# Another order of the lead-in on ScalarE, TensorE and VectorE, and eleven unread matmuls of the identity on TensorE, in a gated top-2 expert kernel

## Chip, cores and metric

The kernel runs on one core of one Trainium2 chip. The metric is device microseconds (us) of one execution; lower is better. The engines are called PE (TensorE), DVE (VectorE), ACT (ScalarE), POOL (GpSimd) and SP (SyncE); every one runs its own instructions in program order and meets the others at semaphores.

## What is computed

Sixty-four sequences of 64 tokens with 256 features pass through a linear layer whose weights are picked by category, then through a mixture of 8 linear experts of which each token uses the best two, and are added to the input:

```python
y      = einsum('bti,bio->bto', x, W[cat]) + b[cat][:, None, :]     # 64 x 64 x 256
logits = einsum('btd,ed->bte', y, gate_w)                           # 8 experts
top_val, top_idx = top_k(logits, 2)
top_w  = softmax(top_val, axis=-1)
y_all  = einsum('btd,edm->btem', y, We)                             # We: 8 x 256 x 256
out    = x + sum(take_along_axis(y_all, top_idx[..., None], 2) * top_w[..., None], 2)
```

All is float32.

## The kernel before

The 4096 tokens are 32 tiles of 128 (two sequences each). Two tiles are a group. The first two tiles are worked as steps of their own (step 0 and step 1); from then on a step is a group. A step passes through these functions, and each names its own engine's instruction:

- `turn` (PE, L458) transposes x into `ps_turn`; `x_copy` (ACT, L237) copies it to `x_turn`.
- `cond` (PE, L471) multiplies it by the picked weights `w_sb`; `h_copy` (ACT, L244) copies the result to `h_tok`.
- `back` (PE, L483) transposes `h_tok` into `ps_back`; `cond_sum` (DVE, L325) adds the bias and gives `h_f`.
- `h_high` (ACT, L253) rounds `h_f` to a high part `h_hi`, and `first_low` (DVE, L333, step 0) or `h_low` (POOL, L215, all later steps) forms the rest, `h_lo`.
- `experts(u, bank)` (PE, L502) multiplies tile u by the gate and the experts in five PSUM banks; each bank takes six matmuls, high by high, high by low and low by high for two halves of the features. Bank 0 holds the gate and expert 0 (264 columns), banks 1 to 3 two experts each (512 columns), bank 4 the last expert (256).
- `top_values` (DVE, L340), `exp_second` (ACT, L260) and some seven small DVE instructions make the two weights of a token; `add_expert` (DVE, L392) then adds the eight experts one after another into `acc`, which SP stores.

The expert weights arrive in `we_f`. `we_high(n)` (ACT, L266) rounds those of bank n to `we_hi`, `we_low(n)` (DVE, L399) subtracts to give `we_lo`. `experts(0, n)` waits for `we_low(n)`, `experts(1, 0)` for the first `add_expert`.

SP issues nearly all loads, in the order of the code: a load of picked weights (`load_w`, L152) first reads its category into a register. ACT issues the small inputs, one of the picked weights (L228) and the first expert's weights (L230). Nothing but the order of the code and the semaphores decides what comes when; the lead-in is the stretch until tile 1 enters `experts`, and it is written out by hand on every engine.

Of the kernel before, what the change touches and what calls it, by code (L numbers as in the profile page):

```python
# [10 lines left out]
ACT = mybir.ActivationFunctionType  # L11

P = 128
# [5 lines left out]
def build(nc, x, cat, W, bias, gate, We, out):  # L19
    B, T, D = x.shape  # L20
    C = W.shape[0]
# [18 lines left out]
    with ctx:  # L40
        def sb(name, shape, dt=F32):
            return ctx.enter_context(nc.sbuf_tensor(name, shape, dt))
# [4 lines left out]
        def sem(name):  # L47
            return ctx.enter_context(nc.semaphore(name))

        ident = sb("ident", [P, P])  # L50
        iota_e = sb("iota_e", [P, E])
        iota_c = sb("iota_c", [C, 1])
# [91 lines left out]
        @block.sync  # L144
        def _(sp):
            def load_x(u):
                sp.dma_start(x_sb[:, u % XRING, :], x_t[u]).then_inc(x_in[u % XRING], 16)

            def load_w(g, t, b):
                at = (g * G + t) * BT + b  # L150
                c = sp.value_load(cats[0:1, at:at + 1], min_val=0, max_val=C - 1)
                sp.dma_start(w_sb[:, g % WRING, t, b], W[bass.ds(c, 1)].rearrange("a (k p) o -> p (a k) o", p=P)  # L152
                             ).then_inc(w_in[g % WRING][t], 16)

            def load_group(g):
                for t in range(G):
                    for b in range(BT):
                        load_w(g, t, b)

            def load_we(n):  # L160
                for e in EXPERTS[n]:
                    sp.dma_start(we_f[:, :, e * D:(e + 1) * D], We[e].rearrange("(k p) m -> p k m", p=P)
                                 ).then_inc(we_in[n], 16)

            sp.dma_start(cats[:], cat.rearrange("(a b) -> a b", a=1)).then_inc(cats_in, 16)
            load_x(0)
            load_x(1)
            sp.wait_ge(cats_in, 16)
            load_w(0, 0, 0)
            load_we(1)  # L170
            load_w(0, 1, 0)
            load_we(2)
            load_w(0, 1, 1)
            load_we(3)
            load_we(4)
            load_x(2)
            load_x(3)
            load_group(1)
            for u in range(2 * G, 4 * G):
                load_x(u)  # L180
            load_group(2)
            for u in range(4 * G, XRING):
                load_x(u)
            for u in range(TILES):
                if u % G == 0 and u // G + WRING < GROUPS:

                    sp.wait_ge(conded, whole(u // G))
                    load_group(u // G + WRING)
                sp.wait_ge(added, (u + 1) * E)
                sp.dma_start(out_t[u], acc[:, u % RING, 1, :]).then_inc(stored[u % RING], 16)  # L190

                if u + XRING < TILES:
                    load_x(u + XRING)
            for j in range(RING):
                sp.wait_ge(stored[j], 16 * TILES // RING)
# [25 lines left out]
        @block.scalar  # L221
        def _(act):
            act.dma_start(cats_all[:], cat.partition_broadcast(C)).then_inc(small_in, 16)
            act.dma_start(bias_sb[:], bias).then_inc(small_in, 16)
            act.dma_start(gate_sb[:], gate).then_inc(small_in, 16)  # L225
            act.wait_ge(cats_in, 16)
            c = act.value_load(cats[0:1, 1:2], min_val=0, max_val=C - 1)  # L227
            act.dma_start(w_sb[:, 0, 0, 1], W[bass.ds(c, 1)].rearrange("a (k p) o -> p (a k) o", p=P)  # L228
                          ).then_inc(w_in[0][0], 16)
            act.dma_start(we_f[:, :, 0:D], We[0].rearrange("(k p) m -> p k m", p=P)).then_inc(we_in[0], 16)  # L230

            def x_copy(step):
                g, t = tiles_of(step)
                act.wait_ge(turned, step + 1)
                if step >= G:
                    act.wait_ge(conded, whole(g - 1))
                nc.scalar.activation(x_turn[:, t], ps_turn[:, t], ACT.Copy).then_inc(xturn_ok, 1)  # L237

            def h_copy(step):
                g, t = tiles_of(step)  # L240
                act.wait_ge(conded, step + 1)
                if step >= G:
                    act.wait_ge(backed, whole(g - 1))
                nc.scalar.activation(h_tok[:, t], ps_cond[:, t], ACT.Copy).then_inc(htok_ok, 1)  # L244

            def h_high(step):
                g, t = tiles_of(step)
                j = g % 2
                act.wait_ge(hf_ok, step + 1)
                if g >= 2:  # L250
                    act.wait_ge(banked, (g - 1) * G * (BANKS - 1))
                    act.wait_ge(hlo_ok, whole(g - 2))
                nc.scalar.activation(h_hi[:, j, t], h_f[:, t], ACT.Copy).then_inc(hhi_ok, 1)  # L253

            def exp_second(u):
                j = u % RING
                act.wait_ge(top_ok, u + 1)
                if u >= RING:
                    act.wait_ge(wt_ok, u - RING + 1)
                nc.scalar.activation(ex[:, j], top[:, j, 0:1], ACT.Exp, bias=top[:, j, 1:2],  # L260
                                     scale=-1.0).then_inc(ex_ok, 1)

            def we_high(n):
                act.wait_ge(we_in[n], 16 * len(EXPERTS[n]))
                cols = slice(EXPERTS[n][0] * D, (EXPERTS[n][-1] + 1) * D)
                nc.scalar.activation(we_hi[:, :, E + cols.start:E + cols.stop], we_f[:, :, cols],  # L266
                                     ACT.Copy).then_inc(wehi_ok, 1)

            x_copy(0)
            act.wait_ge(pre_pe, 1)  # L270
            nc.scalar.activation(gate_f[:], ps_exp[1][:, 0:K * E].rearrange("p (k e) -> p k e", k=K),
                                 ACT.Copy).then_inc(pre_copied, 1)
            act.wait_ge(pre_copied, 1)
            nc.scalar.activation(we_hi[:, :, 0:E], gate_f[:], ACT.Copy).then_inc(gatehi_ok, 1)
            act.wait_ge(pre_pe, 2)
            nc.scalar.activation(bias_t[:].rearrange("p n k b -> p k n b"),
                                 ps_exp[0][:, 0:K * B].rearrange("p (k n b) -> p k n b", k=K, b=BT),
                                 ACT.Copy).then_inc(pre_copied, 1)
            x_copy(1)
            we_high(0)  # L280
            we_high(1)
            h_copy(0)
            h_high(0)
            we_high(2)
            h_copy(1)
            we_high(3)
            h_high(1)
            exp_second(0)
            we_high(4)
            x_copy(whole(1) - 1)  # L290
            h_copy(whole(1) - 1)
            x_copy(whole(2) - 1)
            exp_second(1)
            h_high(whole(1) - 1)
            h_copy(whole(2) - 1)
            x_copy(whole(3) - 1)
            exp_second(2)
            for g in range(1, GROUPS):
                if g + 1 < GROUPS:
                    h_high(whole(g + 1) - 1)  # L300
                if g + 2 < GROUPS:
                    h_copy(whole(g + 2) - 1)
                if g + 3 < GROUPS:
                    x_copy(whole(g + 3) - 1)
                exp_second(g * G + 1)
                if g + 1 < GROUPS:
                    exp_second(g * G + 2)

        @block.vector
        def _(dve):  # L310
# [20 lines left out]
            def first_low():  # L331
                dve.wait_ge(hhi_ok, 1)
                nc.vector.tensor_tensor(h_lo[:, 0, 0:1], h_f[:, 0:1], h_hi[:, 0, 0:1].bitcast(F32),  # L333
                                        ALU.subtract).then_inc(hlo_ok, 1)
# [61 lines left out]
            def we_low(n):  # L396
# [6 lines left out]
            dve.wait_ge(gatehi_ok, 1)  # L403
            nc.vector.tensor_tensor(we_lo[:, :, 0:E], gate_f[:], we_hi[:, :, 0:E].bitcast(F32),
                                    ALU.subtract).then_inc(gatelo_ok, 1)
            we_low(0)
            we_low(1)
            cond_sum(0)
            first_low()
            we_low(2)  # L410
            cond_sum(1)
            we_low(3)
# [36 lines left out]
        def _(pe):  # L449
# [36 lines left out]
            def experts(u, bank):  # L486
# [16 lines left out]
                                                start=(n == 1), stop=(n == 3 * K))  # L503
                last.then_inc(banked if bank else gated, 1)

            pe.wait_ge(ident_ok, 1)
            turn(0)
            pe.wait_ge(small_in, 16 * 3)
            for k in range(K):
# [4 lines left out]
            for k in range(K):  # L514
                last = nc.tensor.matmul(ps_exp[0][:, k * B:(k + 1) * B], bias_sb[:, k * P:(k + 1) * P], onehot_c[:],
                                        start=True, stop=True)
            last.then_inc(pre_pe, 1)
            turn(1)
            cond(0)
            back(0)  # L520
            pe.wait_ge(pre_copied, 2)
            experts(0, 0)
            cond(1)
# [45 lines left out]
```

## Time and profile before

| | us |
|---|---|
| median of 3 runs | 247.65 |
| lowest to highest | 247.45 to 247.86 |
| the profiled execution's own time | 248.39 |
| its span in the trace | 246.3 |

| engine | busy us | share of the span |
|---|---|---|
| PE | 234.1 | 95% |
| DVE | 174.2 | 71% |
| ACT | 41.6 | 17% |
| POOL | 21.5 | 9% |

The profile is one execution, and its time is 2.09 us more than its span: that part lies outside the instructions. Matmuls overlap one another, so the distance between two starts tells their rate better than the duration of one. An operation in float32 whose operands aren't of the rounded type is recorded as two passes (the four records of L515 are two calls, the eight of L471 in one step four).

### The profile page before, as it was taken

The numbers are of one execution on the slowest core, as the hardware profiler recorded it, in microseconds if no ns is written. First come the engines' busy times: TensorE is split into PE (matmuls) and PEld (weight loads), VectorE is DVE, ScalarE is ACT, GpSimd is POOL, SyncE is SP. The second block draws the span as 40 slices with busy tenths as digits, with TensorE's granted clock in tenths as the row PEclk, the third lists the DMA queues.
The fourth block names the chain that finished last, engine by engine and source line by source line (L and its number), as shares of the span: only waits on it lengthen the run. The fifth ranks groups of instructions, "written<-read, shape, count | busy, mean of one in ns | idle before, by whom it ended". The sixth has DMA issues, their size and how long they took to land.

```text
span 246.3 us, 4377 instructions
## 1 busy us (share of the span) xinstructions
PE 234.1 (95%) x1350; PEld 188.6 (77%) x1350; DVE 174.2 (71%) x602; ACT 41.6 (17%) x92; POOL 21.5 (9%) x24
## 2 busy tenths in 40 slices
PE   3498999999999999999999999999999999999994
PEld 2166767878788787878878787887878787888883
DVE  0327656867958586885858687685868679589885
ACT  3432232030020203011020302002020300201000
POOL 1001022020020202002020200102020100202000
PEclk9999999999999999999999999999999999999999
DMA  5997714415253442515253351515233150000001
GB/s 154 362 328 224 229 36 118 141 49 164 66 143 94 128 132 76 158 46 157 78 153 106 91 148 62 170 44 169 68 106 107 35 160 24 21 21 21 23 24 43
DMA packets 28936, 27.59 MB, mean 112 GB/s; under 512 B 2250, under 2 KB 28914, under 8 KB 28914
## 3 DMA queue, kind: packets, MB, share of 16 engines
q1 hardware_dynamic: 28258, 26.75, 35.6%
q10 hardware_dynamic: 656, 0.57, 0.7%
q8 instruction: 11, 0.18, 0.3%
q14 instruction: 11, 0.09, 0.1%
HBM read 23.12 MB, written 4.19 MB: 111 GB/s over the span
## 4 chain that ended last, share of the span: by engine, by line
PE 89%; DVE 3%; DMA 2%; issue 2%; ACT 1%; ACTq 1%; POOL 1%; DVEq 0%
PE ps_exp L502 71%; PE ps_cond L471 11%; PE ps_turn L458 3%; PE ps_back L483 3%; DMA we_f<-We_dram 2%; DVE acc L392 2%; ACT we_hi L266 1%; DVE we_lo L399 1%; POOL h_lo L215 1%; DVE h_f L325 0%; ACTq L227 0%; ACT h_hi L253 0%; ACT x_turn L237 0%; ACTq L225 0%; ACTq L228 0%
## 5 line engine op out<-in xcount | busy, mean ns | idle before, releaser
L392 DVE SCALAR_TENSOR_TENSOR acc<-ps_exp,wt,acc 128x256 f32<-128x256 f32 x224 | 107.2, 479 | 44.8 <-PE ps_exp L502 40.9
L502 PE MATMUL ps_exp<-we_hi,h_hi 128*128 128x512 f32 (+2 forms) x320 | 115.0, 359 | 3.0 <-issue 1.6
L502 PE MATMUL ps_exp<-we_lo,h_hi 128*128 128x512 f32 (+2 forms) x320 | 112.9, 353 | 0.0
L502 PE MATMUL ps_exp<-we_hi,h_lo 128*128 128x512 f32 (+2 forms) x320 | 112.4, 351 | 0.0
L502 PEld LDWEIGHTS ps_exp<-we_hi,h_hi 128*128 128x128 f32 x320 | 60.7, 190 | 13.8 <-issue 4.6
L502 PEld LDWEIGHTS ps_exp<-we_hi,h_lo 128*128 128x128 f32 x320 | 61.0, 191 | 8.8
L502 PEld LDWEIGHTS ps_exp<-we_lo,h_hi 128*128 128x128 f32 x320 | 60.8, 190 | 8.3
L215 POOL TENSOR_TENSOR h_lo<-h_f,h_hi 128x512 fp32r<-128x512 f32 (+1 forms) x16 | 20.6, 1287 | 202.9 <-ACT h_hi L253 202.9
L260 ACT ACTIVATE ex<-top 128x1 f32<-128x1 f32 x32 | 9.4, 295 | 142.2 <-DVE top L340 142.2
L471 PE MATMUL ps_cond<-w_sb,x_turn 128*64 128x256 f32 x256 | 33.2, 402 | 0.1
L471 PEld LDWEIGHTS ps_cond<-w_sb,x_turn 128*64 128x64 f32 x256 | 17.5, 141 | 10.4 <-issue 3.8
L253 ACT ACTIVATE h_hi<-h_f 128x512 fp32r<-128x512 f32 (+1 forms) x17 | 10.3, 607 | 40.0 <-DVE h_f L325 40.0
L392 DVE SCALAR_TENSOR_TENSOR acc<-ps_exp,wt,x_sb 128x256 f32<-128x256 f32 x32 | 15.3, 480 | 0.6
L458 PE MATMUL ps_turn<-ident,x_sb 128*128 128x128 f32 x64 | 11.1, 295 | 4.0 <-DMA x_sb<-x_dram 3.6
L325 DVE TENSOR_TENSOR h_f<-ps_back,bias_t 128x512 f32<-128x512 f32 (+1 forms) x17 | 11.1, 652 | 4.9 <-PE ps_back L483 4.9
L458 PEld LDWEIGHTS ps_turn<-ident,x_sb 128*128 128x128 f32 x64 | 7.0, 144 | 9.6 <-issue 8.9
L483 PE MATMUL ps_back<-ident,h_tok 128*128 128x128 f32 x64 | 10.1, 278 | 2.0 <-ACT h_tok L244 2.0
L244 ACT ACTIVATE h_tok<-ps_cond 128x512 f32<-128x512 f32 (+1 forms) x17 | 9.5, 556 | 8.2 <-PE ps_cond L471 8.2
L483 PEld LDWEIGHTS ps_back<-ident,h_tok 128*128 128x128 f32 x64 | 7.6, 145 | 3.2 <-ACT h_tok L244 2.8
L237 ACT ACTIVATE x_turn<-ps_turn 128x512 f32<-128x512 f32 (+1 forms) x17 | 9.6, 565 | 0.3 <-PE ps_turn L458 0.3
L340 DVE MAX8 top<-ps_exp 128x8 f32<-128x8 f32 x32 | 5.6, 174 | 5.5 <-PE ps_exp L502 5.5
L375 DVE TENSOR_SCALAR wt<-both,inv 128x8 f32<-128x8 f32 x32 | 7.4, 231 | 1.2
(30 smaller groups left out, 60.7 us busy)
## 6 DMA issues: line engine op xcount, KB each, us to landing
w_sb<-W_dram SPq DMA_DIRECT2D x63, 256.0 KB, 3.0
x_sb<-x_dram SPq DMA_DIRECT2D x32, 128.0 KB, 2.2
out_dram<-acc SPq DMA_DIRECT2D x32, 128.0 KB, 1.7
we_f<-We_dram SPq DMA_DIRECT2D x7, 256.0 KB, 4.7
w_sb<-W_dram ACTq DMA_DIRECT2D x1, 256.0 KB, 3.4
we_f<-We_dram ACTq DMA_DIRECT2D x1, 256.0 KB, 5.1
bias_sb<-bias_dram ACTq DMA_DIRECT2D x1, 32.0 KB
cats_all<-cat_dram ACTq DMA_DIRECT2D x1, 8.0 KB
```

The source lines that it names most:

```text
L215: nc.gpsimd.tensor_tensor(h_lo[:, j, t], h_f[:, t], h_hi[:, j, t].bitcast(F32), ALU.subtract).then_inc(hlo_ok, 1)
L237: nc.scalar.activation(x_turn[:, t], ps_turn[:, t], ACT.Copy).then_inc(xturn_ok, 1)
L244: nc.scalar.activation(h_tok[:, t], ps_cond[:, t], ACT.Copy).then_inc(htok_ok, 1)
L253: nc.scalar.activation(h_hi[:, j, t], h_f[:, t], ACT.Copy).then_inc(hhi_ok, 1)
L260: nc.scalar.activation(ex[:, j], top[:, j, 0:1], ACT.Exp, bias=top[:, j, 1:2], scale=-1.0).then_inc(ex_ok, 1)
L325: nc.vector.tensor_tensor(h_f[:, t].rearrange("p g k (b t) -> p (g k b) t", b=BT), ps_back[:, t].rearrange("p g k (b t) -> p (g k b) t", b ...
L375: nc.vector.tensor_scalar(wt[:, j], both[:, j], inv[:, j], None, ALU.mult).then_inc(wt_ok, 1)
L392: nc.vector.scalar_tensor_tensor(out=acc[:, j, e % 2, :], in0=ps_exp[bank][:, at:at + D], scalar=wt[:, j, e:e + 1], in1=before, op0=ALU.mu ...
L458: last = nc.tensor.transpose(ps_turn[:, n, k], x_sb[:, u % XRING, k * P:(k + 1) * P], ident[:])
L471: last = nc.tensor.matmul(ps_cond[b * T:(b + 1) * T, n, :], x_turn[:, n, k, b * T:(b + 1) * T], w_sb[:, g % WRING, n, b, k], start=(k == 0 ...
L483: last = nc.tensor.transpose(ps_back[:, n, k], h_tok[:, n, k * P:(k + 1) * P], ident[:])
L502: last = nc.tensor.matmul(ps_exp[bank][:, 0:width], h[:, j, t, k, :], w[:, k, cols], start=(n == 1), stop=(n == 3 * K))
```

## The change

It does five things.

1. ACT no longer issues the load of the second picked weight of tile 0; SP does, right behind the first one. ACT issues one `ACTIVATE` of one column instead, into a new tile `settled` that nobody reads, ahead of the load of the first expert.
2. On ACT `h_copy(0)` comes ahead of `x_copy(1)`, and `h_high(0)` ahead of `we_high(1)`.
3. On DVE `cond_sum(0)` comes ahead of `we_low(0)`, and `first_low` ahead of `we_low(1)`.
4. On PE `cond(0)` comes ahead of `turn(1)`.
5. PE gets eleven float32 matmuls of the 128 by 128 identity with itself, written to the last expert bank, which nobody reads before it is written anew: 4 ahead of `turn(0)`, 1 ahead of `cond(0)`, 1 ahead of `back(0)`, 5 behind it.

```diff
+        settled = sb("settled", [P, 1])
...
             load_w(0, 0, 0)
+            load_w(0, 0, 1)
             load_we(1)
...
-            act.wait_ge(cats_in, 16)
-            c = act.value_load(cats[0:1, 1:2], min_val=0, max_val=C - 1)
-            act.dma_start(w_sb[:, 0, 0, 1], W[bass.ds(c, 1)].rearrange("a (k p) o -> p (a k) o", p=P)
-                          ).then_inc(w_in[0][0], 16)
+
+            act.wait_ge(filled, 3)
+            nc.scalar.activation(settled[:], iota_e[:, 0:1], ACT.Copy)
             act.dma_start(we_f[:, :, 0:D], We[0].rearrange("(k p) m -> p k m", p=P)).then_inc(we_in[0], 16)
...
+            h_copy(0)
             x_copy(1)
             we_high(0)
+            h_high(0)
             we_high(1)
-            h_copy(0)
-            h_high(0)
...
+            cond_sum(0)
             we_low(0)
+            first_low()
             we_low(1)
-            cond_sum(0)
-            first_low()
...
+            def keep_busy(times):
+
+                for _ in range(times):
+                    nc.tensor.matmul(ps_exp[BANKS - 1][:, 0:P], ident[:], ident[:], start=True, stop=True)
+
             pe.wait_ge(ident_ok, 1)
+            keep_busy(4)
             turn(0)
...
             last.then_inc(pre_pe, 1)
+            keep_busy(1)
+            cond(0)
             turn(1)
-            cond(0)
+            keep_busy(1)
             back(0)
+            keep_busy(5)
             pe.wait_ge(pre_copied, 2)
             experts(0, 0)
```

On PE, from the small transposes of the gate (`ps_exp1`) to the first bank, the kernel before has these rows:

```order
L515 MATMUL ps_exp0<-onehot_c,bias_sb 128x64
L458 MATMUL ps_turn<-ident,x_sb 128x128 [waits x_in1,xturn_ok]
L458 MATMUL ps_turn<-ident,x_sb 128x128
L471 MATMUL ps_cond<-w_sb,x_turn 64x256 [waits w_in0_0,xturn_ok]
L471 MATMUL ps_cond<-w_sb,x_turn 64x256 x3
L483 MATMUL ps_back<-ident,h_tok 128x128 [waits htok_ok]
L483 MATMUL ps_back<-ident,h_tok 128x128
L502 MATMUL ps_exp0<-we_hi,h_hi 128x264 [waits gatelo_ok,welo_ok0,hlo_ok,pre_copied]
```

The changed kernel has, at the same place on PE (`ps_exp4<-ident` are the unread matmuls):

```order
L522 MATMUL ps_exp0<-onehot_c,bias_sb 128x64
L510 MATMUL ps_exp4<-ident 128x128
L472 MATMUL ps_cond<-w_sb,x_turn 64x256 [waits w_in0_0,xturn_ok]
L472 MATMUL ps_cond<-w_sb,x_turn 64x256 x3
L459 MATMUL ps_turn<-ident,x_sb 128x128 [waits x_in1,xturn_ok]
L459 MATMUL ps_turn<-ident,x_sb 128x128
L510 MATMUL ps_exp4<-ident 128x128
L484 MATMUL ps_back<-ident,h_tok 128x128 [waits htok_ok]
L484 MATMUL ps_back<-ident,h_tok 128x128
L510 MATMUL ps_exp4<-ident 128x128 x5
L503 MATMUL ps_exp0<-we_hi,h_hi 128x264 [waits gatelo_ok,welo_ok0,hlo_ok,pre_copied]
```

`cond` of step 0 has passed the transposes of tile 1, and seven of the unread matmuls fill the places around them; the other four stand at the very start, ahead of the first `ps_turn`.

On ACT, from the third load to the rounding of bank 2, the kernel before has (without the reads of the register):

```order
L225 DMA gate_sb<-gate_dram 8x256
...
L228 DMA w_sb<-W_dram 128x2x256
L230 DMA we_f<-We_dram 128x2x256
L237 ACT_TABLE_LOAD
L237 ACTIVATE x_turn<-ps_turn 128x256 [waits turned]
...
L237 ACTIVATE x_turn<-ps_turn 128x256 [waits turned]
L266 ACTIVATE we_hi<-we_f 128x2x256 [waits we_in0]
L266 ACTIVATE we_hi<-we_f 128x2x512 [waits we_in1]
L244 ACTIVATE h_tok<-ps_cond 128x256 [waits conded]
L253 ACTIVATE h_hi<-h_f 128x256 [waits hf_ok]
```

The changed kernel has on ACT in that stretch:

```order
L227 DMA gate_sb<-gate_dram 8x256
L230 ACT_TABLE_LOAD
L230 ACTIVATE settled<-iota_e 128x1 [waits filled]
L231 DMA we_f<-We_dram 128x2x256
L238 ACTIVATE x_turn<-ps_turn 128x256 [waits turned]
...
L245 ACTIVATE h_tok<-ps_cond 128x256 [waits conded]
L238 ACTIVATE x_turn<-ps_turn 128x256 [waits turned]
L267 ACTIVATE we_hi<-we_f 128x2x256 [waits we_in0]
L254 ACTIVATE h_hi<-h_f 128x256 [waits hf_ok]
L267 ACTIVATE we_hi<-we_f 128x2x512 [waits we_in1]
```

The load of the function table now stands ahead of the load of the first expert, and the copies of step 0 stand ahead of the roundings of banks 0 and 1.

On DVE, from the rest of the gate to the rounding rest of bank 2, before and then changed:

```order
L404 TENSOR_TENSOR we_lo<-gate_f,we_hi 128x2x8 [waits gatehi_ok]
L399 TENSOR_TENSOR we_lo<-we_f,we_hi 128x2x256 [waits wehi_ok]
L399 TENSOR_TENSOR we_lo<-we_f,we_hi 128x2x512 [waits wehi_ok]
L325 TENSOR_TENSOR h_f<-ps_back,bias_t 128x256 [waits pre_copied,backed]
L333 TENSOR_TENSOR h_lo<-h_f,h_hi 128x256 [waits hhi_ok]
```

```order
L405 TENSOR_TENSOR we_lo<-gate_f,we_hi 128x2x8 [waits gatehi_ok]
L326 TENSOR_TENSOR h_f<-ps_back,bias_t 128x256 [waits pre_copied,backed]
L400 TENSOR_TENSOR we_lo<-we_f,we_hi 128x2x256 [waits wehi_ok]
L334 TENSOR_TENSOR h_lo<-h_f,h_hi 128x256 [waits hhi_ok]
L400 TENSOR_TENSOR we_lo<-we_f,we_hi 128x2x512 [waits wehi_ok] x2
```

`h_f` and `h_lo` of step 0 have moved up by two and by one of the subtractions.

## Rows read from the trace of the kernel before

**Rows 1.** Stretches: length, busy time of each engine, granted clock, DMA share, GB/s.

```profile
12.92:18.70 5.78, 5.78 (x19) 3.93 (x20) 1.22 (x1) 1.71 (x3) 0.00 (x0) 1.00 0.96 320
23.85:35.38 11.53, 11.20 (x74) 8.10 (x74) 7.34 (x23) 2.96 (x6) 1.28 (x1) 1.00 0.54 159
35.38:242.00 206.62, 206.62 (x1211) 169.79 (x1212) 156.37 (x554) 29.84 (x69) 18.13 (x14) 1.00 0.31 93
```

**Rows 2.** PE in order of time: start, us, line, operation, count, idle before.

```profile
3.57 0.66 PE L458 MATMUL ps_turn<-ident,x_sb 128*128 128x128 f32 x2 [3.57 <-DMA x_sb<-x_dram]
...
4.40 1.09 PE L515 MATMUL ps_exp<-onehot_c,bias_sb 32*128 32x64 f32 x4
...
5.87 0.69 PE L458 MATMUL ps_turn<-ident,x_sb 128*128 128x128 f32 x2 [0.38 <-ACT x_turn L237]
6.67 1.97 PE L471 MATMUL ps_cond<-w_sb,x_turn 128*64 128x256 f32 x8
10.64 0.69 PE L483 MATMUL ps_back<-ident,h_tok 128*128 128x128 f32 x2 [2.00 <-ACT h_tok L244]
12.92 0.56 PE L502 MATMUL ps_exp<-we_hi,h_hi 128*128 128x264 f32 x1 [1.59 <-issue]
...
14.51 1.97 PE L471 MATMUL ps_cond<-w_sb,x_turn 128*64 128x256 f32 x8
...
18.28 0.63 PE L502 MATMUL ps_exp<-we_lo,h_hi 128*128 128x512 f32 x1
18.71 0.50 PE L502 MATMUL ps_exp<-we_hi,h_lo 128*128 128x512 f32 x1
...
19.73 0.39 PE L502 MATMUL ps_exp<-we_hi,h_lo 128*128 128x512 f32 x1
19.96 0.40 PE L502 MATMUL ps_exp<-we_hi,h_hi 128*128 128x512 f32 x1
...
23.85 0.36 PE L502 MATMUL ps_exp<-we_hi,h_hi 128*128 128x264 f32 x1 [1.11 <-DVE acc L392]
```

**Rows 3.** ACT in order of time, its DMA issues (ACTq) too.

```profile
3.61 0.49 ACTq L230 DMA_DIRECT2D we_f<-We_dram  x1
4.13 1.28 ACT L237 ACT_TABLE_LOAD   x1 [4.13 <-issue]
...
8.74 1.58 ACT L266 ACTIVATE we_hi<-we_f 128x512 fp32r<-128x512 f32 x2 [1.76 <-DMA we_f<-We_dram]
10.22 0.36 ACT L244 ACTIVATE h_tok<-ps_cond 128x256 f32<-128x256 f32 x1
11.94 0.42 ACT L253 ACTIVATE h_hi<-h_f 128x256 fp32r<-128x256 f32 x1 [1.36 <-DVE h_f L325]
12.26 1.04 ACT L266 ACTIVATE we_hi<-we_f 128x1024 fp32r<-128x1024 f32 x1
```

**Rows 4.** DVE and the last of POOL's set-up in order of time.

```profile
1.35 0.29 POOL L205 TENSOR_SCALAR_AFFINE_SELECT ident<-ident 128x128 f32<-128x128 f32 x1 [0.15 <-POOL iota_c L202]
...
12.39 0.43 DVE L333 TENSOR_TENSOR h_lo<-h_f,h_hi 128x256 fp32r<-128x256 f32 x1 [0.48 <-ACT h_hi L253]
13.34 1.22 DVE L399 TENSOR_TENSOR we_lo<-we_f,we_hi 128x1024 fp32r<-128x1024 f32 x1 [0.52 <-ACT we_hi L266]
19.46 0.42 DVE L325 TENSOR_TENSOR h_f<-ps_back,bias_t 128x256 f32<-128x256 f32 x1 [4.90 <-PE ps_back L483]
```

**Rows 5.** SP's DMA issues in order of time.

```profile
3.02 0.42 SPq L152 DMA_DIRECT2D w_sb<-W_dram  x1
...
7.82 1.49 SPq L162 DMA_DIRECT2D we_f<-We_dram  x3
...
11.05 3.83 SPq L152 DMA_DIRECT2D w_sb<-W_dram  x4
```

**Rows 6.** Issue to landing in the first 30 us, of w_sb and of we_f.

```profile
DMA to landing us min/median/max: 2.8/3.3/4.4
...
DMA to landing us min/median/max: 3.7/4.7/5.1
```

## The prediction, made before the changed kernel had run

> **What bounds the kernel now.** Read the stretches first [rows 1]. From 35.38 us until 242 PE is busy in all of 206.62 us: nothing but PE's own work sets the pace there, and the change leaves that work as it is. What can be won or lost lies ahead of it. Follow PE through the lead-in next [rows 2]. It sits idle until x lands at 3.57, again for 2.00 us ahead of back(0) at 10.64, for 1.59 us ahead of the first bank at 12.92, and for 1.11 us ahead of tile 1's first bank at 23.85. The stretch from 23.85 to 35.38 is a fixed chain of PE, DVE, ACT and POOL behind that last start (PE has 11.20 us of work in 11.53), so a lead-in that ends earlier moves the end of the kernel by the same amount.
>
> Then look at the rate of PE. The granted clock reads 1.00 in every stretch [rows 1], so it doesn't show what the starts do: two 512-column matmuls start 0.43 us apart at 18.28 and 18.71, and 0.23 us apart at 19.73 and 19.96 [rows 2]. 512 columns in 0.43 us are the level of 1.2 GHz, in 0.23 us that of 2.4 (with a small cost for each). So PE worked at the lower level for its first 15 us and rose just after 18.71; as that matmul's duration of 0.50 lies between 0.63 before it and 0.39 after, I put the rise at 18.9. Before it PE had worked without a pause from 12.92 [rows 1], 6.0 us. The earlier stretch, 3.57 to 8.64 with one pause of 0.38 us [rows 2], did not raise it.
>
> **The point to follow** is the addition h_f of step 1, at 19.46 [rows 4]. DVE waited 4.90 us for it, and behind it come the last subtractions, the weights of tile 0, its first addition and PE's start at 23.85: 4.39 us of DVE and ACT work that the change leaves alone. What h_f of step 1 gains, the kernel gains.
>
> **The change part by part.** *The load moved to SP.* SP issues it behind the first one. Four such issues take 3.83 us [rows 5]; at 0.39 each the three reads of a register between them take 0.76 each. So it is issued at 3.02 + 0.42 + 0.76 = 4.20. It lands 2.8 to 4.4 us later [rows 6], at 7.0 to 8.6; little is queued ahead of it, and I take 3.0, so 7.2. cond(0), which needs it, started at 6.67 [rows 2]: 0.5 later now. Everything behind it on SP is issued 1.15 us later. The last of the weights of bank 3, the second of the three issues from 7.82 on [rows 5], goes from 8.3 to 9.5 and lands at 14.6 at the latest (5.1, [rows 6]); its rounding starts at about 14.4 to 14.9 in the account below, so it is just hidden. The weights of cond(1), issued at 8.5 now, land by 12.9 at the latest, and cond(1) starts after 12.8.
>
> *The table load* of 1.28 us stood at 4.13 and held the first copy until 5.4 [rows 3]. It moves to about 2.3 and ends ahead of the first transposes of x. It would be worth 1 us to turn(1) before; now cond(0) waits for the load until 7.2, so it gives nothing but cover for that wait. The load of the first expert is issued between 2.3 (if the queue doesn't stop for the table) and 4.3 (if it does; it was 3.61) and lands by 9.4, ahead of its use at 9.95. No cost at either end.
>
> *The four unread matmuls at the start.* Two passes each. L515, whose stationary side has 128 columns too, shows four passes in 1.09 us, the last of them 0.42 long, so 0.22 a pass [rows 2] (0.11 at the higher level). Eight passes from 1.7, when the identity is ready [rows 4], to 3.5: x lands at 3.57. At most 0.1 us of delay, hidden by the wait until 7.2. The one ahead of cond(0) is hidden likewise.
>
> *The reordering of step 0.* cond(0) runs 7.2 to 9.2 (1.97). turn(1) and one unread matmul are issued behind it and end their issue at 9.7; h_copy(0), no longer behind two roundings, ends at 9.6 (it ended at 10.58 before [rows 3]). back(0) starts at 9.7 and ends at 10.4; it started at 10.64 before. h_f 10.4 to 10.8. ACT meanwhile copies x of tile 1 and rounds bank 0 (9.95 to 10.55), then h_hi 10.85 to 11.3. DVE subtracts bank 0 (0.69 of work) to 11.5 and h_lo (0.43, [rows 4]) to 11.95. So bank 0 could start at 12.0 in place of 12.92. The roundings of bank 1 end at 12.3 and 13.55, those of bank 2 at 13.35 and 14.8: before bank 1 and 2 want them.
>
> *The five unread matmuls behind back(0).* Ten passes of 0.22 from 10.15: issued until 12.35. They fill the wait for h_lo and overrun it by 0.4. Bounds: at 0.11 a pass they cost nothing, at 0.36 (load and pass not overlapped) they end at 13.8. I take 0.22, the row of the nearest kind. Bank 0 starts at 12.4: 0.5 of the gain is left.
>
> *The clock.* From 7.2 on PE now has work without a pause: cond(0), turn(1), one unread, back(0), five unread, bank 0. If it takes 6.0 us of such work, as from 12.92 to 18.9, it rises at 13.2 instead of 18.9. Bank 0 then takes 12.4 to 13.5 (it took 1.59 at the lower level, 12.92 to 14.51), cond(1) to 14.4 (half of its 1.9), bank 1 six matmuls of 0.23. Its last matmul starts at 15.65 where it started at 18.71; h_f followed that by 0.75, and by some 0.7 at the higher level: 16.35.
>
> The sum: 19.46 - 16.35 = **3.1 us**. By its parts: 0.5 from the earlier start of bank 0 and 2.6 from the raised clock (0.5 in bank 0, 0.9 in cond(1), 1.1 in bank 1, 0.1 in back(1)). 248.39 - 3.1 = 245.3 for a profiled execution. The median of the runs lies 0.74 under the profiled one; nothing in the sum touches that, so I carry it whole: **244.6**.
>
> The Trainium skill bears on the moment of the rise. In "TensorE: Matmul & The Clock Gate", section "What's actually happening", it says that the moment isn't tied to the kernel's first matmul and moves from run to run, and that a kernel is not to be fitted to one count of slow matmuls. By it the 6.0 us is one draw, and the rise could come 1 or 2 us to either side, worth half of that in time: 243.6 to 245.6 around my value. The trace has a single rise and can't show that. The same section holds the ramp for worth under 1% of a kernel; by that alone the gain would end below 2.5 us, at 245.2, between my value and the half-way case below.
>
> **Rivals.**
>
> *Half-way.* Unread matmuls and transposes are short passes behind long loads of weights; if they don't count as work like the banks do, the clock rises about half-way. Say at 15.5: bank 0 and cond(1) stay slow until then and end at 15.7 instead of 14.4, h_f of step 1 comes at 17.5: a gain of 2.0, 246.4 profiled, 245.7 as a median. For it speaks that 3.57 to 8.64, full of just such short passes, raised nothing.
>
> *Early.* With the four at the start PE works from 1.75 to 5.7 without a pause, and the clock might rise there and outlast the 1.5 us of waiting. cond(0) then ends at 8.2, back(0) at 9.0, but the rounding of bank 0 waits for its load until 9.4, h_lo is ready at 11.0, bank 0 starts there, bank 1 behind the loads of cond(1) at 12.9, and h_f of step 1 at 14.8: a gain of 4.6, 243.8 profiled, 243.1 as a median. Against it: 5.07 us of work with a short pause didn't do it before.
>
> *Only the order.* The unread matmuls do nothing to the clock, which rises as late behind bank 0 as before. Then everything is as before from bank 0 on, 0 to 0.5 us earlier: 247.2 to 247.7 as a median.
>
> *Slower.* The unread matmuls don't raise the clock and stand in the way. It needs the moved load to land late: at the worst landing of 4.4 us cond(0) starts at 8.6, ends at 10.6, back(0) is issued at 11.1 and the ten passes run to 13.8. Bank 0 starts 0.9 us later than the 12.92 of before: 248.55 as a median. It decides from a landing later than 7.7 on, where bank 0 is no longer earlier, and only if the clock stays low as long as before.
>
> **How the numbers follow.** The forecast, 244.6, has 0.60: every wait in it has rows, and the cover from 7.2 to 12.4 is closed. Early has 0.08, half-way 0.16, only the order 0.11, slower 0.05. The range goes from 243.1, the early case, to 246.4, the half-way case without the 0.74 of the profiled run. It leaves out "only the order" and "slower", 0.16, and takes in a clock 2 us to either side and a load that lands 0.8 us late. A measurement can tell some 0.2% here, 0.5 us. The first three cases are faster, 0.84, and a little of "only the order" too: 0.85. Same 0.10, slower 0.05.
>
> **What would show it.** In the profile after: cond(0) starts near 7.2 and waits for a load; no pause of PE over 0.2 us from there to bank 0; bank 0 starts near 12.4; matmuls of bank 1 start 0.23 us apart, not 0.43; h_f of step 1 near 16.4, tile 1's first bank near 20.7, with the pause of 1.1 us still ahead of it; the start at 35.38 moved to 32.3. I would be wrong if the starts in bank 1 are 0.43 apart, if a rounding or a load of the banks is late where the clock no longer hides it, or if PE finds new waits behind 32 us, since the loads of the groups are issued 1.15 us later while their use comes 3.1 earlier.

## The result and the profile after

| | before | after |
|---|---|---|
| median of 5 runs, us | 247.45 | 245.80 |
| lowest to highest | 246.90 to 247.86 | 245.61 to 246.29 |
| the profiled execution's own time | 248.39 | 245.61 |
| its span | 246.3 | 243.8 |

The ratio of after to before is 0.9935, 95% interval 0.9906 to 0.9964: the kernel is 1.65 us faster by the medians. The two profiled executions lie 2.78 us apart. That difference of more than one microsecond between two ways to read one change is the main lesson below.

The changed kernel's PE in order of time, to set beside [rows 2] (columns as there):

```profile
1.70 2.08 PE L510 MATMUL ps_exp<-ident 128*128 128x128 f32 x8 [1.70 <-POOL ident L207]
3.57 0.64 PE L459 MATMUL ps_turn<-ident,x_sb 128*128 128x128 f32 x2
...
5.39 0.80 PE L510 MATMUL ps_exp<-ident 128*128 128x128 f32 x2
7.74 1.97 PE L472 MATMUL ps_cond<-w_sb,x_turn 128*64 128x256 f32 x8 [1.56 <-DMA w_sb<-W_dram]
9.65 0.69 PE L459 MATMUL ps_turn<-ident,x_sb 128*128 128x128 f32 x2
10.13 0.64 PE L510 MATMUL ps_exp<-ident 128*128 128x128 f32 x2
10.55 0.63 PE L484 MATMUL ps_back<-ident,h_tok 128*128 128x128 f32 x2
10.98 1.53 PE L510 MATMUL ps_exp<-ident 128*128 128x128 f32 x10
12.69 0.36 PE L503 MATMUL ps_exp<-we_hi,h_hi 128*128 128x264 f32 x1 [0.17 <-DVE h_lo L334]
...
13.58 1.08 PE L472 MATMUL ps_cond<-w_sb,x_turn 128*64 128x256 f32 x8
...
15.64 0.40 PE L503 MATMUL ps_exp<-we_lo,h_hi 128*128 128x512 f32 x1
15.87 0.40 PE L503 MATMUL ps_exp<-we_hi,h_lo 128*128 128x512 f32 x1
...
20.90 0.36 PE L503 MATMUL ps_exp<-we_hi,h_hi 128*128 128x264 f32 x1 [1.11 <-DVE acc L393]
```

PE has a pause of 1.56 us, for a load, ahead of cond(0), and is then busy but for 0.17 us until bank 0. cond(1) takes 1.08 us where it took 1.97, and bank 1's matmuls start 0.23 us apart: the level of 2.4 GHz. Ten passes behind back(0) take 1.53 us from start to end; at the lower level such ten took 2.34 (a second execution, below). From that I estimate the rise within them, near 11.6 us, against 18.9 in the kernel before. Ahead of tile 1 stands the same pause of 1.11 us.

The changed kernel's ACT and its DMA issues, beside [rows 3]:

```profile
2.25 1.28 ACT L230 ACT_TABLE_LOAD   x1 [2.25 <-issue]
2.31 0.40 ACTq L231 DMA_DIRECT2D we_f<-We_dram  x1
...
9.75 0.39 ACT L245 ACTIVATE h_tok<-ps_cond 128x256 f32<-128x256 f32 x1 [3.97 <-PE ps_cond L472]
...
10.65 0.62 ACT L267 ACTIVATE we_hi<-we_f 128x512 fp32r<-128x512 f32 x1
11.68 0.42 ACT L254 ACTIVATE h_hi<-h_f 128x256 fp32r<-128x256 f32 x1 [0.41 <-DVE h_f L326]
```

And its DVE, beside [rows 4]:

```profile
12.16 0.42 DVE L334 TENSOR_TENSOR h_lo<-h_f,h_hi 128x256 fp32r<-128x256 f32 x1
...
16.52 0.42 DVE L326 TENSOR_TENSOR h_f<-ps_back,bias_t 128x256 f32<-128x256 f32 x1 [1.08 <-PE ps_back L484]
```

h_copy(0) now starts right behind cond(0) and waits for nothing else. h_f of step 1, the point to follow, came at 19.46 and comes at 16.52, 2.94 us earlier.

The chain of work that ended last says what the early part hangs on (start, duration, what):

```profile
3.01 0.42 SPq L153
3.47 0.28 SPq L152
3.78 0.16 SPq L152
4.20 3.40 DMA w_sb<-W_dram
...
7.74 1.97 PE ps_cond L472 x8
```

Before, the chain ran through the first expert's weights. Now it runs through the load that was moved to SP: issued at 4.20, landed 3.40 us later.

The 2.94 us arrive nearly whole. SP's last store is issued at 244.17 before:

```profile
244.17 0.33 SPq L190 DMA_DIRECT2D out_dram<-acc  x1
```

and at 241.31 after, 2.86 us earlier:

```profile
241.31 0.33 SPq L192 DMA_DIRECT2D out_dram<-acc  x1
```

The spans differ by 2.5, since this last store took some 0.4 us longer to land, and what lies outside the span is 1.81 us in place of 2.09. Behind the lead-in the pace is the same: tile 1's first bank starts at 20.90 for 23.85, and the start at 35.38 comes at 32.44, 2.94 us earlier, which leaves 11.54 us between the two where there were 11.53.

### The profile page after: what moved, and what is told of

It reads as the page before. It is cut to its first block, busy times and chain, and to the rows that moved or that the text cites. A ratio compares the mean times of both kernels' runs of the same rounds, so it can differ in the third digit from the quotient of the medians.

```text
span 243.8 us, 4419 instructions
## 1 busy us (share of the span) xinstructions
PE 235.5 (97%) x1372; PEld 191.3 (78%) x1372; DVE 174.2 (71%) x602; ACT 42.0 (17%) x93; POOL 21.5 (9%) x24
## 4 chain that ended last, share of the span: by engine, by line
PE 90%; DVE 4%; DMA 1%; issue 1%; SPq 1%; ACT 1%; POOL 1%; DVEq 0%
PE ps_exp L503 71%; PE ps_cond L472 12%; PE ps_turn L459 3%; PE ps_back L484 3%; DVE acc L393 2%; DMA w_sb<-W_dram 1%; DVE we_lo L400 1%; DVE h_f L326 1%; POOL h_lo L217 1%; SPq L152 0%; SPq L148 0%; ACT h_hi L254 0%; ACT x_turn L238 0%; SPq L153 0%; DVE both L365 0%
## 5 line engine op out<-in xcount | busy, mean ns | idle before, releaser
L472 PE MATMUL ps_cond<-w_sb,x_turn 128*64 128x256 f32 x256 | 32.3, 394 | 1.6 <-DMA w_sb<-W_dram 1.6
L472 PEld LDWEIGHTS ps_cond<-w_sb,x_turn 128*64 128x64 f32 x256 | 17.2, 139 | 11.4 <-issue 4.5
```

Source lines behind the costliest of these rows:

```text
L472: last = nc.tensor.matmul(ps_cond[b * T:(b + 1) * T, n, :], x_turn[:, n, k, b * T:(b + 1) * T], w_sb[:, g % WRING, n, b, k], start=(k == 0 ...
```

## The experiments

Twelve experiments ran, three of them repeats without an edit, in three groups that each shared a chip and its runs of the kernel before (median 247.30 of 27 runs, 247.37 of 11, 247.52 of 29). A ratio is to those runs; medians of different groups come from different chips.

### Which edit does it: four kernels

**Order only.** All `keep_busy` calls are taken out of the changed kernel:

```diff
-            keep_busy(4)
             turn(0)
...
-            keep_busy(1)
             cond(0)
             turn(1)
-            keep_busy(1)
             back(0)
-            keep_busy(5)
```

> The changed kernel without its eleven unread matmuls; everything else as changed. Theory (the raised clock is most of the gain): the clock rises late, after bank 0, starts in bank 1 are 0.43 us apart again, bank 0 starts near 12.6 us (at 12.69 with the unread ones), and 0.2 to 0.7 us of the 1.65 us that separate the medians are left: 246.8 to 247.3. Rival (the order of the copies is the gain): 245.6 to 246.2, as the changed kernel.

Measured: 246.61 us (245.07 to 247.42, 12 runs), ratio 0.9964 (0.9941 to 0.9986). Its PE:

```profile
8.07 1.98 PE L472 MATMUL ps_cond<-w_sb,x_turn 128*64 128x256 f32 x8 [2.62 <-DMA w_sb<-W_dram]
...
12.77 0.56 PE L503 MATMUL ps_exp<-we_hi,h_hi 128*128 128x264 f32 x1 [1.56 <-DVE h_lo L334]
...
16.26 0.67 PE L503 MATMUL ps_exp<-we_hi,h_hi 128*128 128x512 f32 x1
16.77 0.39 PE L503 MATMUL ps_exp<-we_lo,h_hi 128*128 128x512 f32 x1
```

Bank 0 starts where it does with the unread matmuls, but at the lower level, and the clock rises in the first matmul of bank 1. The median lies between the two ranges, 0.2 below the theory's and 0.4 above the rival's. What is left of the change here, the three orders with the moved load and the moved table load, gives about 0.7 us; the unread matmuls give the other 0.8. The rival, that the order is the whole gain, isn't borne out by the medians, but the runs overlap: three of the twelve took 245.07 to 245.55, as little as the changed kernel. By the table further down, a time so low means an early h_f of step 1, so without the unread matmuls too it can come early; it does so less often.

**Unread only.** The kernel before with the eleven unread matmuls:

```diff
+            keep_busy(4)
             turn(0)
...
+            keep_busy(1)
             turn(1)
             cond(0)
+            keep_busy(1)
             back(0)
+            keep_busy(5)
```

> The kernel before with the eleven unread matmuls alone, 4 ahead of turn(0), 1 ahead of turn(1), 1 ahead of back(0), 5 behind it; loads and orders as before. Theory (the clock is the gain): h_copy(0) still waits behind two roundings until 10.6 us, so PE has a pause of over 1 us between cond(0) and back(0), but works without one from 10.6 on (it did from 12.92): the clock rises 1 to 3 us earlier than in the kernel before, 246.2 to 247.0. Rival (the cover needs the new order, since the pause ahead of back(0) breaks the work): 247.3 to 247.7, as before.

Measured: 246.37 us (244.94 to 246.75, 10 runs), ratio 0.9956 (0.9938 to 0.9973), as the theory had it. PE still paused 0.81 us ahead of back(0), and the clock rose inside cond(1), near 15.1:

```profile
14.34 1.42 PE L471 MATMUL ps_cond<-w_sb,x_turn 128*64 128x256 f32 x8
```

Both halves of the change work alone, each for 0.7 to 0.9 us.

**The late six.** The changed kernel without the first five:

```diff
-            keep_busy(4)
             turn(0)
...
-            keep_busy(1)
             cond(0)
```

> The changed kernel without the first five unread matmuls (4 ahead of turn(0), 1 ahead of cond(0)); the six around back(0) stay. Theory (the cover from cond(0) on does it, the first five lie ahead of a wait of 1.5 us and do nothing): 245.6 to 246.0, as the changed kernel. Rival (the early work prepares the rise): the clock rises later and the time is 246.3 or more.

Measured: 245.57 us (245.07 to 246.68, 6 runs), ratio 0.9939 (0.9917 to 0.9962): as the changed kernel.

**The early five.** The changed kernel without the six around back(0):

```diff
             turn(1)
-            keep_busy(1)
             back(0)
-            keep_busy(5)
```

> The changed kernel with the first five unread matmuls only; the six around back(0) are left out. Theory (the cover around back(0) is what raises the clock early): bank 0 runs at the lower level, 246.5 to 247.3. Rival (six are not needed, work from 7.7 us on with short pauses is enough): 245.6 to 246.0.

Measured: 247.05 us (244.94 to 248.65, 12 runs), ratio 0.9972 (0.9941 to 1.0003). The slowest run stays out of the ratio, and without it the median is 246.69. No better than the order alone (246.61). Its profiled execution had bank 0 at 12.20, but the rise only near 18.1:

```profile
12.20 0.56 PE L503 MATMUL ps_exp<-we_hi,h_hi 128*128 128x264 f32 x1 [1.56 <-DVE h_lo L334]
...
17.99 0.45 PE L503 MATMUL ps_exp<-we_hi,h_lo 128*128 128x512 f32 x1
```

The two kernels together say that the six around back(0) carry the gain of the unread matmuls, and that no effect of the first five can be told.

### Is the rise a fixed moment: the kernel before, twice more

> The kernel before, unchanged, once more with a profile. Theory (the clock rises at a moment that differs from run to run, and the time follows): the rise comes elsewhere than at 18.9 us, between 16.3 and 19.7, and the span stands to 246.3 by half of the shift. Rival (a profiled run is 0.7 us slow and the rise is fixed): rise at 18.9 again and 248.4 us.

> The kernel before, unchanged, a third profile. As for the second: by the theory a third moment of the rise; by the rival the same 18.9.

Both are the kernel before with no edit. PE where the rate changes, first in the second profile, then in the third:

```profile
17.44 0.63 PE L502 MATMUL ps_exp<-we_hi,h_lo 128*128 128x512 f32 x1
17.86 0.47 PE L502 MATMUL ps_exp<-we_hi,h_hi 128*128 128x512 f32 x1
18.18 0.40 PE L502 MATMUL ps_exp<-we_lo,h_hi 128*128 128x512 f32 x1
```

```profile
17.62 0.52 PE L502 MATMUL ps_exp<-we_hi,h_lo 128*128 128x512 f32 x1
```

Placed as in the first profile, from where the duration lies between the two levels, the rise is near 18.0, and near 17.8 in the third; they took 247.96 and 247.90 us. With bank 0 at 12.92, 12.93 and 13.11, the three profiles of one kernel have the rise 6.0, 5.1 and 4.7 us after it. The fixed rise falls. The other half of the rival, that a profiled run is slow, does not fall by these two: both lie over the median of the runs beside them (247.37), by 0.59 and 0.53 us. Of the 67 runs of the kernel before in the three groups four took longer than the first profile's 248.39, so such times also come in other runs.

### Where the load belongs: three kernels

**Load on ACT.** The changed kernel with this load back on ACT, ahead of the table load:

```diff
             load_w(0, 0, 0)
-            load_w(0, 0, 1)
...
+            act.wait_ge(cats_in, 16)
+            c = act.value_load(cats[0:1, 1:2], min_val=0, max_val=C - 1)
+            act.dma_start(w_sb[:, 0, 0, 1], W[bass.ds(c, 1)].rearrange("a (k p) o -> p (a k) o", p=P)
+                          ).then_inc(w_in[0][0], 16)
             act.wait_ge(filled, 3)
```

> The changed kernel, but the load of the second picked weight stays on ACT, where it stood, ahead of the table load. Theory (cond(0) waits for that load alone, issued at 4.20 by SP and at 3.16 by ACT): cond(0) starts near 6.6 in place of 7.74, bank 0 by up to 1 us earlier, 245.0 to 245.4. Rival (the table load, now 1 us later, or the load of the first expert gives the time back): 245.6 to 246.0.

Measured: **244.43 us** (244.21 to 244.93, 6 runs), ratio 0.9883 (0.9850 to 0.9916), the best of this study together with its variant without `settled` below. Its PE:

```profile
6.80 1.98 PE L474 MATMUL ps_cond<-w_sb,x_turn 128*64 128x256 f32 x8 [0.62 <-DMA w_sb<-W_dram]
...
11.75 0.36 PE L505 MATMUL ps_exp<-we_hi,h_hi 128*128 128x264 f32 x1
```

cond(0), bank 0 and h_f of step 1 (15.58) all come 0.94 us earlier than in the changed kernel. The changed kernel's second execution, further down, has these three at 7.43, 12.66 and 16.74, so a part of the 0.94 is one draw of the late load. The gain by medians is 1.37, more than I expected; as the two medians come from different chips, take each from its own kernel before (2.94 against 1.65 and 1.72), and it is 1.2 to 1.3.

**Load on SP alone.** The kernel before with only this part of the change:

```diff
             load_w(0, 0, 0)
+            load_w(0, 0, 1)
...
-            act.wait_ge(cats_in, 16)
-            c = act.value_load(cats[0:1, 1:2], min_val=0, max_val=C - 1)
-            act.dma_start(w_sb[:, 0, 0, 1], W[bass.ds(c, 1)].rearrange("a (k p) o -> p (a k) o", p=P)
-                          ).then_inc(w_in[0][0], 16)
```

> The kernel before with one edit: the load of the second picked weight of tile 0 goes from ACT to SP, as in the change. Theory (the later load is hidden in the old order, as h_copy(0) waited behind two roundings until 10.2 us while cond(0) was done at 8.6): cond(0) starts near 7.7 and the time is as before, within 0.3 us. Rival (a later cond(0) costs what it is late, 1.1 us): 248.3 to 248.6.

Measured: 247.52 us (246.65 to 248.49, 12 runs), before 247.52, ratio 1.0014 (0.9996 to 1.0031). In its trace:

```profile
7.36 1.97 PE L468 MATMUL ps_cond<-w_sb,x_turn 128*64 128x256 f32 x8 [1.33 <-DMA w_sb<-W_dram]
10.69 0.69 PE L480 MATMUL ps_back<-ident,h_tok 128*128 128x128 f32 x2 [1.36 <-ACT h_tok L241]
```

cond(0) is 0.7 late, back(0) 0.05 (it was 10.64). ACT's load of the first expert goes out earlier by this edit too, at 2.24 where it was 3.61; the copy still had to wait, for the second rounding, until 10.27. In the old order the copy behind two roundings hid the late load; the new order took the cover away, and then the load costs 0.94 us in the two profiles set side by side above.

**Without the unread ACTIVATE.** The load on ACT, and no `settled`:

```diff
-            act.wait_ge(filled, 3)
-            nc.scalar.activation(settled[:], iota_e[:, 0:1], ACT.Copy)
```

> The changed kernel with the load of the second picked weight on ACT and without the unread ACTIVATE of one column, so that the table load comes behind the load of the first expert. Theory (cond(0) waits for the load until 6.8, the table load is hidden): the table load starts near 4.1, the first copy ends near 5.8, 244.2 to 244.7 as with it. Rival (the early table load is worth its 0.5 us): 244.9 or more.

Measured: 244.40 us (244.34 to 244.83, 6 runs), ratio 0.9892 (0.9871 to 0.9913). The table load stood at 4.14, the first copy ended at 5.82, cond(0) began at 6.74 behind its load. The early table load is worth nothing.

### More cover, less cover, and the change again

**Gap filled.** The changed kernel with five unread matmuls ahead of cond(0):

```diff
-            keep_busy(1)
+            keep_busy(5)
             cond(0)
```

> The changed kernel with five unread matmuls instead of one ahead of cond(0), so that PE works from 1.7 us on through the wait for the load. Theory (unbroken work raises the clock, and then it stays up): the clock is up before cond(0) ends, bank 0 starts near 12.0 us, 244.6 to 245.4. Rival (the unread matmuls count for little, what raises the clock is the work from cond(0) on): 245.6 to 246.0.

Measured: 245.43 us (244.73 to 245.55, 6 runs), ratio 0.9914 (0.9881 to 0.9947), between the two expectations. Its PE:

```profile
1.70 2.08 PE L510 MATMUL ps_exp<-ident 128*128 128x128 f32 x8 [1.70 <-POOL ident L207]
3.57 0.63 PE L459 MATMUL ps_turn<-ident,x_sb 128*128 128x128 f32 x2
4.14 0.38 PE L517 MATMUL ps_exp<-ident,gate_sb 8*128 8x8 f32 x2
4.37 1.09 PE L522 MATMUL ps_exp<-onehot_c,bias_sb 32*128 32x64 f32 x4
5.39 2.50 PE L510 MATMUL ps_exp<-ident 128*128 128x128 f32 x10
7.87 1.98 PE L472 MATMUL ps_cond<-w_sb,x_turn 128*64 128x256 f32 x8
9.78 0.48 PE L459 MATMUL ps_turn<-ident,x_sb 128*128 128x128 f32 x2
10.10 0.39 PE L510 MATMUL ps_exp<-ident 128*128 128x128 f32 x2
...
12.36 0.36 PE L503 MATMUL ps_exp<-we_hi,h_hi 128*128 128x264 f32 x1 [0.49 <-DVE h_lo L334]
```

PE has records without a pause from 1.70 on, yet cond(0) ran at the lower level to its end and the rise came only near 10.0, over 8 us after 1.70. The theory that unbroken work of any kind raises the clock falls by this. That the unread ones do nothing falls by the other kernels. How much they count is open.

**Order with the load on ACT, no unread matmuls.** The kernel with the load on ACT, its `keep_busy` calls taken out as in the first experiment.

> The changed kernel with the load of the second picked weight on ACT and without the eleven unread matmuls. Theory: bank 0 starts near 11.8 us as with the unread ones, but at the lower level; 0.9 to 1.6 us slower than the same kernel with them (244.43), 245.3 to 246.0. Rival (with the earlier start the clock rises in time by itself): 244.3 to 244.8.

Measured: 246.14 us (244.14 to 247.12, 12 runs), ratio 0.9944 (0.9915 to 0.9972). That is 0.1 slower than the theory's range. Bank 0 started at 11.40, earlier than expected, and the clock rose near 17.4:

```profile
17.19 0.54 PE L505 MATMUL ps_exp<-we_hi,h_lo 128*128 128x512 f32 x1
```

The unread matmuls are worth 1.7 us here by the medians, where it was 0.8 behind the late load, and the spread is 0.7 us with them (6 runs) and 3.0 without (12 runs). Two of the twelve, 244.14 and 244.24, are as fast as the best with them. Without the unread matmuls the load on ACT is worth less: 246.14 against 246.61, 0.5 us, or 0.7 with each taken from its own kernel before.

**The change once more.** No edit.

> The changed kernel, unchanged, on the same chip as the three kernels beside it. Theory (the measured gain is 1.65 us, and the profiled gain of 2.8 was a late rise of the clock in the profiled run of before): 1.5 to 2.0 us under the median of before. Rival (the medians were a draw): 2.5 us or more under it, as the two traces stand.

Measured: 245.80 us (245.15 to 247.30, 12 runs), ratio 0.9939 (0.9918 to 0.9960): 1.72 under its before. In this execution the ten passes stayed at the lower level:

```profile
7.43 1.98 PE L472 MATMUL ps_cond<-w_sb,x_turn 128*64 128x256 f32 x8 [1.25 <-DMA w_sb<-W_dram]
...
10.67 2.34 PE L510 MATMUL ps_exp<-ident 128*128 128x128 f32 x10
12.66 0.57 PE L503 MATMUL ps_exp<-we_hi,h_hi 128*128 128x264 f32 x1
...
13.21 0.28 PE L503 MATMUL ps_exp<-we_hi,h_lo 128*128 128x264 f32 x1
```

The rise came near 13.1, 1.5 us later than in the first profile, and the run took 0.14 us more (245.75).

### All fourteen profiled executions

Starts in us; the rise is an estimate from durations between the two levels (for the ten passes, from their total); the last column is the execution's own time less the start of h_f.

| kernel | cond(0) | bank 0 | rise | h_f of step 1 | own time | difference |
|---|---|---|---|---|---|---|
| before | 6.67 | 12.92 | 18.9 | 19.46 | 248.39 | 228.93 |
| before, second | 6.64 | 12.93 | 18.0 | 19.06 | 247.96 | 228.90 |
| before, third | 6.62 | 13.11 | 17.8 | 19.10 | 247.90 | 228.80 |
| load on SP alone | 7.36 | 12.97 | 16.6 | 18.45 | 247.45 | 229.00 |
| unread only | 6.75 | 12.74 | 15.1 | 17.59 | 246.55 | 228.96 |
| order only | 8.07 | 12.77 | 16.6 | 18.34 | 247.42 | 229.08 |
| early five | 7.51 | 12.20 | 18.1 | 18.70 | 247.68 | 228.98 |
| late six | 8.00 | 13.24 | 13.7 | 17.30 | 246.31 | 229.01 |
| the change | 7.74 | 12.69 | 11.6 | 16.52 | 245.61 | 229.09 |
| the change, again | 7.43 | 12.66 | 13.1 | 16.74 | 245.75 | 229.01 |
| gap filled | 7.87 | 12.36 | 10.0 | 16.25 | 245.35 | 229.10 |
| load on ACT, no unread | 6.71 | 11.40 | 17.4 | 17.99 | 246.94 | 228.95 |
| load on ACT | 6.80 | 11.75 | 11.4 | 15.58 | 244.51 | 228.93 |
| load on ACT, no `settled` | 6.74 | 11.69 | 11.0 | 15.53 | 244.39 | 228.86 |

The start of h_f of step 1 plus 229.0 us gives every one of the fourteen times within 0.2 us, over a range of 4 us. That one start is the time of this kernel.

One thing in the table isn't explained. Seven rows are of kernels that leave the wait ahead of bank 0 uncovered (the three of before, load on SP alone, order only, early five, load on ACT without unread matmuls). In six of them the profiled execution lies 0.5 to 0.8 us over the median of its runs. In the other seven it lies within 0.2 of it, but for the late six (0.74 over). Whether a profiled execution tends to have a later rise was not tested.

## Why the prediction was right, and where it missed

- *The forecast* was 244.6 us in a range from 243.1 to 246.4. The measured 245.80 lies inside the range, 1.2 over the forecast: the gain is 1.65 where 3.05 was expected.
- *The bound* was read rightly. The gain is made ahead of h_f of step 1 and kept: 2.94 us there, 2.86 at the last store, and the fourteen executions show the same.
- *The moved load.* Predicted landing 7.2, measured 7.6 (and cond(0) at 7.43 to 8.07 in six traces with the load on SP in the new order). The term was 0.2 to 0.9 too small, of it 0.14 from landing to start, which the sum left out. I took 3.0 us from the bounds 2.8 to 4.4 and called little queued ahead; the row of this load says 3.40. The prediction also priced this move at no more than the loss of 0.5 at cond(0) and never compared it with leaving the load on ACT: that costs 0.94 in the trace, 1.2 to 1.4 by the medians.
- *Table load.* Both ends were without cost; the trace shows the first expert's load issued at 2.31, inside the table load, so the queue doesn't stop for it.
- *The reordering.* Bank 0's last operand was ready at 12.6 where I had 12.0, the 0.5 of the late cond(0) and 0.1. The order alone gave 0.7 by the medians against my 0.5, though its bank 0 started only 0.15 earlier in the trace; where the rest of it comes from wasn't measured, nor which of the three orders gives it. With the load on ACT the same order started bank 0 at 11.40, 1.5 earlier than before.
- *The five behind back(0).* Priced at 0.22 a pass, 0.4 over. In the profile the clock rose among them and they ended inside the wait for h_lo; in the second execution they took 0.20 a pass and ended the wait at 12.66, 0.4 past h_lo. Right in kind and size.
- *The clock.* The rise was placed at 13.2; it came at 11.6 and 13.1. h_f of step 1 was predicted at 16.35 and came at 16.52 and 16.74. In the first profile that was in part luck: cond(0) was 0.54 late, and the early rise gave 0.37 of it back. In the second nothing cancelled: cond(0) was 0.23 late and the rest took 0.16 more than the sum had. So the predicted time of a profiled execution, 245.3, stands against 245.61 and 245.75, 0.3 to 0.45 off. The 6.0 us of unbroken work behind it was one draw: over the table the rise follows bank 0 by 3.6 to 6.0 us where nothing covered the wait ahead of it.
- *The step that failed* is "The median of the runs lies 0.74 under the profiled one; nothing in the sum touches that, so I carry it whole". The 0.74 was no fixed cost of a profiled execution: in the changed kernel the two profiled executions lie 0.19 and 0.05 under their medians. It lay ahead of h_f of step 1, in a late rise. As everything behind that start takes 229.0 us, an execution at the median of before, 247.4, has its h_f near 18.4 (an estimate), where the first profile has 19.46; the load on SP alone, with h_f at 18.45, took 247.45 and had its rise near 16.6. Since the sum replaced a late rise by an early one, it had already spent the 0.74; subtracting it again gave 244.6. Without it the forecast is 245.3, and the measured 245.80 is 0.5 away. Why all three profiles of the kernel before have a rise later than that stays open.
- *The Trainium skill* says in "TensorE: Matmul & The Clock Gate", "What's actually happening", that the moment of the rise moves from run to run. The traces agree, with 17.8 to 18.9 us in one kernel and 11.6 to 13.1 in the other. It was read for the spread of the changed kernel and not applied to the kernel before. The section's figure of under 1% of a kernel for the ramp was taken as a bound for the whole gain. What the unread matmuls alone gave agrees with it, 0.3% behind the late load and 0.7% with the load on ACT; the whole gain of the latter, 1.2%, holds the reordering too and is no measure of the ramp.
- *Rivals.* "Half-way" named 245.7 as a median, closest to the result, with the wrong mechanism: the rise was not half-way. (Its sum is also 0.15 short: a cond(1) that ends 1.3 later than 14.4 puts h_f at 17.65, not 17.5.) "Early" didn't happen: work from 1.70 to 6.2 raised nothing. "Only the order" isn't borne out: the unread matmuls add 0.8 by the medians, though there the two intervals overlap (0.9941 to 0.9986 without them, 0.9918 to 0.9960 with them). With the load on ACT they lie apart on one chip (0.9915 to 0.9972 without, 0.9871 to 0.9913 with them and without `settled`). "Slower" was nearer than thought: in the profile of the late six the load landed at 7.86, past the 7.7 from which it decides, cond(0) started at 8.00 and bank 0 at 13.24, later than the 12.92 of before. The rise at 13.7 kept it from deciding.

## What to carry to other kernels

Before adding or subtracting the gap between a profiled run and the median, find what that run did differently; a single trace of a kernel that starts at the lower clock holds one draw of the rise, so take two or three, and set each beside the median of its own runs. When an order is changed so that a wait disappears, look again at everything that the wait had hidden: a load that could be late for nothing was the next bound, worth 1.2 to 1.4 us with the unread matmuls in place and 0.5 to 0.7 without. Here unread matmuls helped where they closed the gaps between real work and the first long run of PE, not at the far end of a wait. They made low times frequent; the best single runs without them were as fast.

## What the runs showed of the hardware that was not expected

- Eight us of PE records without a pause, about half of them from unread float32 matmuls of 128 columns, did not raise the clock before 10.0 us, while 3.9 us of cond(0), transposes and unread ones did in another execution. A busy PE row is no sure sign that the rise is near.
- The column of the granted clock read 1.00 [rows 1] in stretches where matmuls of 512 columns started 0.43 us apart. In these traces the distance of starts and the durations tell the two levels, that column doesn't.
- With the load on ACT the spread was narrow with unread matmuls: 244.21 to 244.93 (6 runs) against 244.14 to 247.12 without (12 runs). With the load on SP it was not: 245.15 to 247.30 in twelve runs of the changed kernel, 245.07 to 247.42 without them.
- ACT issues a DMA inside its table load (2.31 to 2.71 within 2.25 to 3.53).
